# The count stage of a two-layer graph kernel: accumulator adds on GpSimd, key one-hots alone on VectorE

## The chip, the cores and the metric

One core of a Trainium2 chip runs the whole kernel as one program. The metric is the device time of one execution in microseconds. The engines are named as in the profile: PE (TensorE), DVE (VectorE), ACT (ScalarE), POOL (GpSimd) and SP (SyncE, which here only starts DMAs). A name with a q behind it (DVEq, POOLq) is the sequencer of that engine, which handles register loads, waits and loops.

## The reference

There are 3125 nodes with 64 features and 103125 edges (two directions of 50000 random edges, and a loop at each node), sorted by destination, each with one of 32 types. Two graph layers follow each other:

```python
# layer 0: two hops with the symmetric norm, a linear map, relu, residual, layernorm
deg = segment_sum(ones, col); norm = rsqrt(deg)[row] * rsqrt(deg)[col]
for _ in range(2):
    h = segment_sum(norm[:, None] * h[row], col)
x = layernorm(x + relu(h @ W.T + b))
# layer 1: messages by relation, mean over the in-degree, self term, residual, layernorm
rel_weight = einsum('rb,bio->rio', coeff, basis)
for r in range(32):
    out = out.at[dst].add((x[src] @ rel_weight[r]) * (edge_type == r)[:, None])
x = layernorm(x + out / max(in_degree, 1) + x @ self_weight + bias)
```

## The kernel before

The two hops of layer 0 are done with a dense matrix of edge counts, `adj`, of 128 partitions by 25 by 3144 fp16 in SBUF: a source node is written as `hi * 125 + lo`, and `adj[lo, hi, n]` is the number of edges from it to node n. Partition 125 collects the in-degree. The **count stage** builds this matrix, and it is the stage that the change touches. After it come the hops (products with slices of `adj`, L804) and the message stage of layer 1 (L835 onward), which takes most of the rest of the time.

The edges are cut into NG = 202 groups of 512 (J = 4 tiles of 128). As destinations are sorted, the edges of one group fall into a window of W = 18 neighbouring nodes; a group's window starts at a base node that the kernel works out at run time and keeps in the table `bases`. With these data one pass over the 202 groups is enough. For each group g:

- SP loads the group's terms, and PE makes the distances to `lo` with four small matmuls (`distance`, L721); ACT turns them into the lo one-hots (`one_hot`, L476).
- DVE makes four key one-hots, one a tile, by comparing `iota_k` with the tile's column of `keys`, 128x450 fp16 to fp16 (`one_hots`, L992). It works AHEAD = 3 groups ahead, with four buffers `ohk`.
- PE multiplies the two one-hots, four matmuls with 450 columns, into one bank of PSUM (`window`, L729).
- ACT copies the bank to one of four fp16 buffers `kept` (`keep_window`, L481).
- DVE adds `kept` to the 25 pieces of 18 columns of `adj` that the window covers, in place (`add_window`, L1002). Windows of neighbouring groups overlap, so each add waits until the one ahead of it has ended (`win_free`). The base is read into registers of DVE (`bases_of`, L996), four at a time in the steady loop and one at a time for the last six groups.

ACT may overwrite `kept[s]` when the add four groups back has ended; PE may overwrite a PSUM bank when its window four groups back has been kept. POOL zeroes parts of `adj` before the stage (the memsets L379, L381, L384) and has nothing to do in it. The order on each engine is written out by hand with semaphores: `key_ready` (DVE's one-hots), `win_done` (PE), `win_kept` (ACT), `win_free` (the adds). After the loop DVE moves the keys and bases on for a next pass (L1019, L1020), and `counts_done` (L1023) lets the hops' preparation start.

Of the kernel before, what the change touches and what calls it, by code (L numbers as in the profile page):

```python
# [24 lines left out]
N, D, E, R, B = 3125, 64, 103125, 32, 30  # L25
LO, HI = 125, 25
# [3 lines left out]
NG = -(-E // GE)  # L30
# [3 lines left out]
AHEAD = 3  # L34
STEADY = (NG - AHEAD) // 4
NQUAD = NG // 4
ONE = LO
W = 18
# [40 lines left out]
class SumSignals:  # L79


    def __init__(self, sem, name):
        self.made = sem(name + "_made")
        self.stored = sem(name + "_stored")
        self.iota = sem(name + "_iota")
        self.idx_ready = sem(name + "_idx_ready")
        self.taken = sem(name + "_taken")
        self.got = [sem(f"{name}_got{i}") for i in range(4)]
        self.apart = sem(name + "_apart")
        self.oh_ready = sem(name + "_oh_ready")  # L90
        self.done = sem(name + "_done")
        self.free = sem(name + "_free")
        self.acc = sem(name + "_acc")
        self.step = sem(name + "_step")
        self.shift = sem(name + "_shift")
        self.spread = sem(name + "_spread")
# [27 lines left out]
def build(nc, x, src, dst, typ, w, b, basis, coeff, selfw, bias, out):  # L124
    fp32, i32 = mybir.dt.float32, mybir.dt.int32
    fp16 = mybir.dt.float16
    ALU, ACT, AX = mybir.AluOpType, mybir.ActivationFunctionType, mybir.AxisListType
    ctx = ExitStack()
    with ctx:
# [3 lines left out]
        def sem(name):  # L133
            return ctx.enter_context(nc.semaphore(name))
# [7 lines left out]
        adj = sb("adj", [P, HI, ND], fp16)  # L142
# [84 lines left out]
        kept = [u2[:, 2 * J * (KW + P):2 * J * (KW + P) + KW], u0[:, 2 * J * KW:2 * J * KW + KW], kept3[:, :], u3[:, 0:KW // 2].bitcast(fp16)]  # L227
# [7 lines left out]
        bases, columns, firsts = tabl[0:1, :], tabl[32:33, :], tabl[64:65, :]  # L235
        cnts = sb("cnts", [1, 2], fp32)
        passes = sb("passes", [1, 3], i32)
# [32 lines left out]
        keys_made, keys_transposed, keys_copied, bases_transposed, tables_made, counts_zeroed = (sem(n) for n in ("keys_made", "keys_transposed", "keys_copied", "bases_transposed", "tables_made", "counts_zeroed"))  # L270
        key_ready, win_done, win_free, win_kept = (sem(n) for n in ("key_ready", "win_done", "win_free", "win_kept"))
        terms_constants_set, terms_made, terms_stored, terms_begun, lo_distance = (sem(n) for n in ("terms_constants_set", "terms_made", "terms_stored", "terms_begun", "lo_distance"))
        terms_loaded = [sem(f"terms_loaded{s}") for s in range(4)]
        degrees_product, counts_done, hop1_operand_ready, hop_product, hop_read, hop2_operand_ready, variance_ready, root_ready = (sem(n) for n in ("degrees_product", "counts_done", "hop1_operand_ready", "hop_product", "hop_read", "hop2_operand_ready", "variance_ready", "root_ready"))
        x1_ready, x1_transposed, x1T_copied, self_product, self_kept, parts_ready, rows_stored = (sem(n) for n in ("x1_ready", "x1_transposed", "x1T_copied", "self_product", "self_kept", "parts_ready", "rows_stored"))
# [3 lines left out]
        EDGE = [SumSignals(sem, n) for n in ("deg", "hop1", "hop2")]  # L279
# [11 lines left out]
        def _(sp):  # L291
# [36 lines left out]
            many = sp.value_load(passes[0:1, 2:3], min_val=0, max_val=1)  # L328
            for k, features in ((DEG, ones), (HOP1, prop), (HOP2, prop)):
                with sp.If(many != 0):  # L330
                    sp.wait_ge(EDGE[k].made, 1)
                    sp.dma_start(feature_dram.rearrange("(h l) d -> l h d", l=LO), features[0:LO, :, :]).then_inc(EDGE[k].stored, 16)
                    sp.wait_ge(EDGE[k].stored, 16)

# [22 lines left out]
        def _(pool):  # L357
# [25 lines left out]
            pool.wait_ge(terms_made, 1)  # L383
            pool.memset(zero_lists[0], 0.0).then_inc(counts_zeroed, 1)  # L384

            def gather_all(S, rows_of):

                m2 = pool.value_load(passes[0:1, 1:2], min_val=1, max_val=N)
                with pool.Fori(0, m2) as v:
                    def gather(g, s):  # L390
                        pool.wait_ge(S.idx_ready, v * NG + g + 1)
                        pool.sem_inc(S.taken, 1)
                        for j in range(J):
                            pool.indirect_dma_start(got[:, s, j, :], None, rows_of,
                                                    bass.IndirectOffsetOnAxis(ap=idx[:, s, j:j + 1], axis=0)).then_inc(S.got[s], 16)

                    with pool.Fori(0, NQUAD) as i:
                        for s in range(4):
                            gather(i * 4 + s, s)
                    for s in range(2):  # L400
                        gather(NQUAD * 4 + s, s)
# [6 lines left out]
            many = pool.value_load(passes[0:1, 2:3], min_val=0, max_val=1)  # L408
            for S in EDGE:
                with pool.If(many != 0):  # L410
                    pool.wait_ge(S.made, 1)
                    pool.iota(iota_2, [[1, KW2]], base=0, channel_multiplier=0, allow_small_or_imprecise_dtypes=True).then_inc(S.iota, 1)
                    pool.wait_ge(S.stored, 16)
                    gather_all(S, feature_dram)
# [18 lines left out]
        def _(act):  # L433
# [96 lines left out]
            many = act.value_load(passes[0:1, 2:3], min_val=0, max_val=1)  # L530
            for k in (DEG, HOP1, HOP2):
                with act.If(many != 0):
                    act.wait_ge(EDGE[k].made, 1)
                    number_all(EDGE[k])
                    if k == DEG:
                        act.wait_ge(degrees_redone, 1)
                        act.activation(dinv[:], deg[:], ACT.Sqrt).then_inc(roots_redone, 1)
                if k == DEG:

                    for c, (a, z) in enumerate(HALVES):  # L540
                        act.wait_ge(features_scaled, c + 1)
                        act.copy(split1[0:LO, a:z, 0:D], prop[0:LO, a:z, :]).then_inc(first_part_made, 1)

                if k == HOP1:
                    for n in range(4):
                        act.wait_ge(rel_product, 5)
                        act.copy(relF[0:D, :].rearrange("i (r o) -> i o r", r=R)[:, 16 * n:16 * (n + 1), :], ps[0:D, 4 + n, :].rearrange("i (o r) -> i o r", r=R)).then_inc(rel_copied, 1)
# [110 lines left out]
        def _(pe):  # L658
# [129 lines left out]
            def edge_by_edge(k):  # L788
                with pe.If(many != 0):
                    pe.wait_ge(EDGE[k].shift, 1)  # L790
                    pe.matmul(ps[:, 3, 0:GP], onesrow, shift_row, start=True, stop=True).then_inc(EDGE[k].spread, 1)
                    pe.wait_ge(EDGE[k].made, 1)
                    add_up_all(EDGE[k])
                    pe.wait_ge(EDGE[k].shift, 2)

            edge_by_edge(DEG)

# [102 lines left out]
        def _(dve):  # L900
# [81 lines left out]

            m1 = dve.value_load(passes[0:1, 0:1], min_val=1, max_val=N)
            dve.wait_ge(constants_made, 2)
            dve.wait_ge(counts_zeroed, 14)
            dve.wait_ge(xw_product, 7)
            dve.wait_ge(terms_stored, 16 * STORED)
            dve.sem_inc(win_free, 4)
            with dve.Fori(0, m1) as v:
                def one_hots(g, s):  # L990
                    for j in range(J):
                        last = dve.tensor_scalar(ohk[s][:, j, :], iota_k[:], keys[:, j, bass.ds(g, 1)], None, ALU.is_equal)  # L992
                    last.then_inc(key_ready, 1)

                def bases_of(g, n):
                    return nc.values_load_multi_w_load_instructions(bases[0:1, bass.ds(g, n)], engines=[mybir.EngineType.DVE], min_val=0, max_val=N)[1]  # L996

                def add_window(g, s, done, base):
                    dve.wait_ge(win_kept, done + 4)  # L999
                    dve.wait_ge(win_free, done + 3)  # L1000
                    a = adj[:, :, bass.ds(base, W)]
                    dve.tensor_tensor(a, a, kept[s].rearrange("p (h n) -> p h n", h=HI), ALU.add).then_inc(win_free, 1)  # L1002

                for g in range(AHEAD):
                    one_hots(g, g)
                with dve.Fori(0, STEADY) as i:
                    for s in range(4):
                        g = i * 4 + s
                        one_hots(g + AHEAD, (s + AHEAD) % 4)
                        if s == 0:  # L1010
                            base = bases_of(g, 4)
                        add_window(g, s % 4, v * NG + g + 1, base[s])
                for g in range(4 * STEADY, NG):
                    base, = bases_of(g, 1)
                    if g + AHEAD < NG:
                        one_hots(g + AHEAD, (g + AHEAD) % 4)
                    add_window(g, g % 4, v * NG + g + 1, base)

                dve.tensor_scalar(keys, keys, -float(KW), None, ALU.add).then_inc(next_windows_set, 1)  # L1019
                dve.tensor_scalar(bases, bases, float(W), float(N), ALU.add, ALU.min).then_inc(next_windows_set, 1)  # L1020
                dve.wait_ge(next_windows_set, v * 2 + 2)
            step(dve.memset(deg[:], 1.0))
            dve.nop().then_inc(counts_done, 1)  # L1023

# [63 lines left out]
            def edge_by_edge(k, use):  # L1088


                with dve.If(many != 0):
# [18 lines left out]
                    then(dve.memset(acc, 0.0))  # L1110
                    if k == DEG:
                        then(dve.memset(ones, 1.0))
                    dve.nop().then_inc(S.made, 1)
                    sum_all(S)
                    then(dve.tensor_copy(columns, columns_kept))
                    use(then)
# [182 lines left out]
```

## Time and profile before

| what | value |
|---|---|
| median of 3 runs | 1902.58 us |
| lowest and highest run | 1896.03 and 1910.47 us |
| the profiled execution, whole | 1902.86 us |
| its span in the trace | 1901.1 us |
| mean granted TensorE clock | 0.823 of full speed |
| PE busy | 1402.6 us (74%) |
| DVE busy | 930.7 us (49%) |
| ACT busy | 761.6 us (40%) |
| POOL busy | 700.0 us (37%), all but some 16 us of it the gathers of the message stage |

The profile is of one execution. Its page gives busy time by engine, the span in 40 slices, the chain of work that ended last, and the costliest groups of instructions; the trace answers closer questions: groups of instructions in a stretch, the waits, the instructions in order of time, and the busy time and granted clock of each stretch. Full speed of the granted clock is 2.4 GHz; 0.50 is the lower level, 1.2 GHz. The count stage runs from about 44 to 349 us.

### The profile page before, as it was taken

Reading aid. Unit: us, or ns where it says so; the run is one execution under the profiler, and the core shown is the slowest. Engines: PE = TensorE matmul, PEld = TensorE weight load, DVE = VectorE, ACT = ScalarE, POOL = GpSimd, SP = SyncE. Lnnn points to the kernel's source line nnn. Section 1 sums busy time; section 2 is a strip of 40 time slices with the busy share of each in tenths; the row PEclk is TensorE's granted clock in tenths of the full one; section 3 lists DMA queues with packets and bytes.
Section 4 is the critical chain, followed back from the end, with each engine's and each line's share of the span. In section 5 each row is a group of like instructions: output and inputs, shape, how many; then the busy total and the mean of one; then the engine's idle time right before and its main releaser. Section 6 shows DMA issues by size and latency. Waiting matters only on the chain.

```text
span 1901.1 us, 39466 instructions
## 1 busy us (share of the span) xinstructions
PE 1402.6 (74%) x12560; PEld 1050.4 (55%) x12560; DVE 930.7 (49%) x3052; ACT 761.6 (40%) x1212; POOL 700.0 (37%) x601
## 2 busy tenths in 40 slices
PE   5888888696527777777777777777777777777795
PEld 4333333485316556555556556655665566666685
DVE  7888888556604333333333333333333333333364
ACT  6666666201204333333333333333333333333352
POOL 3000000000174455555554555555455534445320
PEclk8999999799858778777877788777778877777788
DMA  2000000100111001000100100010100100001000
GB/s 62 2 2 2 2 2 2 16 14 11 46 36 27 26 25 26 25 25 25 26 25 24 25 25 25 25 25 24 25 25 25 25 24 25 25 24 25 13 6 18
DMA packets 39776, 40.75 MB, mean 21 GB/s; under 512 B 25323, under 2 KB 25932, under 8 KB 39657
## 3 DMA queue, kind: packets, MB, share of 16 engines
q0 software_dynamic: 18432, 18.91, 4.8%
q1 hardware_dynamic: 18007, 20.33, 3.9%
q10 hardware_dynamic: 3282, 0.82, 0.2%
q8 instruction: 29, 0.48, 0.1%
q14 instruction: 26, 0.21, 0.0%
HBM read 36.94 MB, written 2.39 MB: 21 GB/s over the span
## 4 chain that ended last, share of the span: by engine, by line
PE 54%; issue 22%; DVE 11%; DVEq 5%; another core or an unknown queue 3%; ACT 3%; DMA 1%; ACTq 0%; SPq 0%
PE ps L864 22%; PE ps L872 16%; PE ps L850 11%; DVE u L992 4%; DVE adj L1002 2%; DVEq L996 2%; PE ps L804 2%; ACT adj L601 2%; DVEq L992 1%; PE ps L862 1%; PE ps L781 1%; PE ps L692 1%; DVEq L999 1%; DMA xs<-in_x 1%
## 5 line engine op out<-in xcount | busy, mean ns | idle before, releaser
L423 POOL DMA_INDIRECT adj<-x_rows,idx x576 | 683.2, 1186 | 775.3 <-ACT idx L575 610.2
L1209 DVE TENSOR_SCALAR adj<-adj,u 125x1024 f16<-125x1024 f16 x580 | 260.4, 486 | 813.0 <-PE ps L864 419.8
L864 PE MATMUL ps<-u,adj 125*128 125x128 f16 x5800 | 463.4, 239 | 175.7 <-issue 172.0
L864 PEld LDWEIGHTS ps<-u,adj 125*128 125x128 f16 x5800 | 398.2, 108 | 232.7 <-issue 219.3
L872 PE MATMUL ps<-adj,u 128*64 128x126 f32 (+1 forms) x1856 | 298.7, 321 | 105.6 <-issue 103.6
L872 PEld LDWEIGHTS ps<-adj,u 128*64 128x64 f32 x1856 | 260.6, 166 | 153.2 <-issue 151.1
L582 ACT COPY adj<-ps 128x576 f32<-128x576 f32 x202 | 129.8, 643 | 533.3 <-PE ps L850 451.7
L850 PE MATMUL ps<-adj 128*128 128x288 f16 x1616 | 262.5, 308 | 81.6 <-issue 53.6
L850 PEld LDWEIGHTS ps<-adj 128*128 128x128 f16 x1616 | 154.4, 102 | 164.5 <-issue 90.1
L1199 DVE TENSOR_SCALAR adj<-u,key 128x576 f16<-128x576 f16 x808 | 240.6, 368 | 2.4 <-DVE adj L1189 0.7
L597 ACT ACTIVATE adj<-adj 125x1024 f16<-125x1024 f16 x145 | 153.2, 1057 | 209.3 <-remote 147.8
L729 PE MATMUL ps<-u 128*128 128x450 f16 x808 | 189.7, 356 | 50.8 <-ACT u L476 42.8
L992 DVE TENSOR_SCALAR u<-iota_k,u 128x450 f16<-128x450 f16 x808 | 215.8, 333 | 0.9 <-issue 0.9
L594 ACT ACTIVATE adj<-adj,u 125x1024 f16<-125x1024 f16 x145 | 166.0, 1145 | 0.1
L476 ACT ACTIVATE u<-ps 128x500 f16<-128x500 f32 x202 | 119.1, 590 | 97.8 <-PE ps L729 97.5
L729 PEld LDWEIGHTS ps<-u 128*128 128x128 f16 x808 | 65.7, 97 | 119.0 <-ACT u L476 49.8
L405 POOL IOTA u<- 128x576 f16 x1 | 0.6, 612 | 327.1 <-DVEq L1084 327.1
L721 PEld LDWEIGHTS ps<-u 5*128 5x128 f16 x808 | 45.1, 93 | 77.4 <-issue 77.4
L804 PE MATMUL ps<-u,adj 125*125 125x128 f16 x1250 | 78.9, 224 | 4.2 <-issue 2.4
L1002 DVE TENSOR_TENSOR adj<-adj,u 128x450 f16 x152 | 64.1, 421 | 36.0 <-issue 32.3
L481 ACT CAST u<-ps 128x450 f16<-128x450 f32 x152 | 80.4, 529 | 1.1 <-PE ps L729 1.1
L804 PEld LDWEIGHTS ps<-u,adj 125*125 125x125 f16 x1250 | 78.0, 141 | 4.6 <-issue 4.4
(170 smaller groups left out, 610.9 us busy)
## 6 DMA issues: line engine op xcount, KB each, us to landing
adj<-in_src SPq DMA_DIRECT2D x29, 448.0 KB
adj<-x_rows,idx POOLq DMA_INDIRECT x576
u<-lo_terms SPq DMA_DIRECT2D x202, 3.0 KB
adj<-in_src SPq DMA_DIRECT2D x29, 52.0 KB
lo_terms<-u SPq DMA_DIRECT2D x2, 384.0 KB
xs<-in_x ACTq DMA_DIRECT2D x1, 700.0 KB
x_rows<-u SPq DMA_DIRECT2D x25, 28.0 KB
u<-u SPq DMA_DIRECT2D x1, 512.0 KB, 4.3
```

The source lines that it names most:

```text
L423: pool.indirect_dma_start(got16[:, s, j, :], None, x1_rows, bass.IndirectOffsetOnAxis(ap=idx[:, s, j:j + 1], axis=0)).then_inc(MSG.got[s], 16)
L582: act.copy(sums[:, z, :, k * W:(k + 1) * W].rearrange("p r (h n) -> p r h n", h=2), ps[:, 2 * o:2 * o + 2, 0:HZ].rearrange("p h (n r) -> p ...
L594: act.activation(apart_3[0:LO, (z * NMA + a) % 2, :], picks16[0:LO, z, :], ACT.Abs, scale=-1.0, bias=nodes_at[0:LO, h:h + 1]).then_inc(MSG ...
L597: act.activation(masks[0:LO, (z * HI + h) % RING, :], apart_3[0:LO, (z * NMA + a) % 2, :], ACT.Relu, scale=-1.0, bias=1.0).then_inc(MSG.ac ...
L729: last = pe.matmul(ps[:, s, 0:KW], ohl[:, s % 2, j, :], ohk[s][:, j, :], start=(j == 0), stop=(j == J - 1))
L804: last = pe.matmul(ps[0:LO, n % 2, 0:2 * D], adj[0:LO, h, q * LO:(q + 1) * LO], parts[0:LO, h, :], start=(h == 0), stop=(h == HI - 1))
L850: last = pe.matmul(ps[:, 2 * o + h, 0:HZ], rows_at[:, j, :], oh3[:, t, j, h * HZ:(h + 1) * HZ], start=(j == 0), stop=(j == J - 1))
L864: last = pe.matmul(ps[:, 5 + c // J, c % J * P:(c % J + 1) * P], masks[0:LO, (z * HI + h) % RING, c * P:(c + 1) * P], split1[0:LO, h, :], ...
L872: last = pe.matmul(ps[0:D, 4 + 3 * z, 0:n * W], relF[:, r * D:(r + 1) * D], sums[:, z, r, 0:n * W], start=(r == 0), stop=(r == R - 1))
L992: last = dve.tensor_scalar(ohk[s][:, j, :], iota_k[:], keys[:, j, bass.ds(g, 1)], None, ALU.is_equal)
L1199: last = dve.tensor_scalar(oh3[:, t, j, :], iota_3, key3[:, j, bass.ds(g, 1)], None, ALU.is_equal)
L1209: dve.tensor_scalar(masks[0:LO, (z * HI + h) % RING, :], picks16[0:LO, z, :], nodes_at[0:LO, h:h + 1], None, ALU.is_equal).then_inc(MSG.dv ...
```

## The change

GpSimd takes over the in-place adds of the kept windows, and with them the load of each window's base from the table. Its loop has one base load for each group, then waits for `win_kept` (the group's window is in `kept`) and for `win_free` (the add ahead of it has ended), then adds. DVE's loop keeps the key one-hots alone. Since DVE no longer waits for kept windows, it waits for `win_done` of the group whose buffer it writes next. It waits for the last add behind its loop, before it moves keys and bases on, and POOL waits for that (`next_windows_set`) ahead of a next pass. The rest of the diff takes one semaphore's duty over to another in a path for nodes with very many edges that these data do not take.

```diff
@@ gpsimd, behind the memset of L384
+            pool.wait_ge(tables_made, 1)
+            m1 = pool.value_load(passes[0:1, 0:1], min_val=1, max_val=N)
+            pool.wait_ge(counts_zeroed, 14)
+            with pool.Fori(0, m1) as v:
+                def add_window(g, s):
+                    base = nc.values_load_multi_w_load_instructions(bases[0:1, bass.ds(g, 1)], engines=[mybir.EngineType.Pool], min_val=0, max_val=N)[1][0]
+                    pool.wait_ge(win_kept, v * NG + g + 5)
+                    pool.wait_ge(win_free, v * NG + g + 4)
+                    a = adj[:, :, bass.ds(base, W)]
+                    pool.tensor_tensor(a, a, kept[s].rearrange("p (h n) -> p h n", h=HI), ALU.add).then_inc(win_free, 1)
+
+                pool.wait_ge(next_windows_set, v * 2 + 1)
+                pool.sem_inc(adds_begun, 1)
+                with pool.Fori(0, NQUAD) as i:
+                    for s in range(4):
+                        add_window(i * 4 + s, s)
+                for g in range(4 * NQUAD, NG):
+                    add_window(g, g % 4)
@@ vector
-            dve.wait_ge(counts_zeroed, 14)
             dve.wait_ge(xw_product, 7)
             dve.wait_ge(terms_stored, 16 * STORED)
             dve.sem_inc(win_free, 4)
+            dve.sem_inc(next_windows_set, 1)
             with dve.Fori(0, m1) as v:
-                def bases_of(g, n):
-                    return nc.values_load_multi_w_load_instructions(bases[0:1, bass.ds(g, n)], engines=[mybir.EngineType.DVE], min_val=0, max_val=N)[1]
-
-                def add_window(g, s, done, base):
-                    dve.wait_ge(win_kept, done + 4)
-                    dve.wait_ge(win_free, done + 3)
-                    a = adj[:, :, bass.ds(base, W)]
-                    dve.tensor_tensor(a, a, kept[s].rearrange("p (h n) -> p h n", h=HI), ALU.add).then_inc(win_free, 1)
-
                 for g in range(AHEAD):
                     one_hots(g, g)
                 with dve.Fori(0, STEADY) as i:
                     for s in range(4):
                         g = i * 4 + s
+                        dve.wait_ge(win_done, v * NG + g + 4)
                         one_hots(g + AHEAD, (s + AHEAD) % 4)
-                        if s == 0:
-                            base = bases_of(g, 4)
-                        add_window(g, s % 4, v * NG + g + 1, base[s])
-                for g in range(4 * STEADY, NG):
-                    base, = bases_of(g, 1)
-                    if g + AHEAD < NG:
-                        one_hots(g + AHEAD, (g + AHEAD) % 4)
-                    add_window(g, g % 4, v * NG + g + 1, base)
+                for g in range(4 * STEADY, NG - AHEAD):
+                    dve.wait_ge(win_done, v * NG + g + 4)
+                    one_hots(g + AHEAD, (g + AHEAD) % 4)
+                dve.wait_ge(win_free, v * NG + NG + 4)
```

## Rows read from the trace of the kernel before

**Rows 1.** Busy time by engine, granted clock: the count stage, and its first 6 us
```profile
core 0: us, PE busy (x) PEld busy (x) DVE busy (x) ACT busy (x) POOL busy (x), PEclk, DMA share, GB/s
44.00:349.00 305.00, 253.55 (x1604) 109.54 (x1604) 268.02 (x1011) 205.97 (x405) 0.00 (x0) 0.99 0.01 2
...
44.00:50.00 6.00, 4.54 (x17) 1.67 (x18) 5.43 (x21) 2.79 (x6) 0.00 (x0) 0.50 0.00 1
```

**Rows 2.** Groups of instructions, 44 to 349 us (busy, mean ns, idle before)
```profile
L992 DVE TENSOR_SCALAR u<-iota_k,u 128x450 f16<-128x450 f16 x808 | 215.8, 333 | 0.9 <-issue 0.9
L729 PE MATMUL ps<-u 128*128 128x450 f16 x808 | 189.7, 356 | 50.8 <-ACT u L476 42.8 <-issue 0.7
L476 ACT ACTIVATE u<-ps 128x500 f16<-128x500 f32 x202 | 119.1, 590 | 97.8 <-PE ps L729 97.5 <-DVEq L988 0.2
...
L1002 DVE TENSOR_TENSOR adj<-adj,u 128x450 f16 x152 | 64.1, 421 | 36.0 <-issue 32.3 <-ACT u L481 2.1 <-DVE adj L1002 1.6
...
L1002 DVE TENSOR_TENSOR adj<-adj,kept 128x450 f16 x50 | 20.8, 416 | 0.7 <-ACT kept L481 0.7
```

**Rows 3.** Who waited for whom, 44 to 349 us (total us, times, longest)
```profile
ACT u L476 <- PE ps L729: 97.5, 200, 1.9
...
DVE adj L1002 <- issue: 32.3, 47, 0.8
```

**Rows 4.** In order of time, 200 to 206 us (start, us, instruction)
```profile
200.48 0.50 DVE L1002 TENSOR_TENSOR adj<-adj,u 128x450 f16 x1 [0.71 <-issue]
...
202.12 1.07 DVE L992 TENSOR_SCALAR u<-iota_k,u 128x450 f16<-128x450 f16 x4
...
203.11 0.38 DVE L1002 TENSOR_TENSOR adj<-adj,kept 128x450 f16 x1
...
203.41 1.07 DVE L992 TENSOR_SCALAR u<-iota_k,u 128x450 f16<-128x450 f16 x4
```

**Rows 5.** The adds of line 1002: ns min/median/max, first and last start
```profile
L1002 DVE TENSOR_TENSOR adj<-adj,u x152: 380/418/509, 48.4 to 348.7; 128x450 f16 x152
```

**Rows 6.** Page, costliest groups: other fp16 compares of DVE
```profile
L1209 DVE TENSOR_SCALAR adj<-adj,u 125x1024 f16<-125x1024 f16 x580 | 260.4, 486 | 813.0 <-PE ps L864 419.8
...
L1199 DVE TENSOR_SCALAR adj<-u,key 128x576 f16<-128x576 f16 x808 | 240.6, 368 | 2.4 <-DVE adj L1189 0.7
```

**Rows 7.** In order of time, 6 to 38 us: DVE beside the memsets of POOL
```profile
7.28 4.49 POOL L379 MEMSET adj<- 128x4800 f32 x1
7.73 1.22 DVE L914 TENSOR_REDUCE sm<-adj 128x2 f32<-128x1024 f32 x1
...
10.11 1.68 DVE L917 TENSOR_SCALAR sm<-sm 128x2 f32<-128x2 f32 x1
...
11.83 0.17 DVE L918 TENSOR_SCALAR sm<-sm 128x2 f32<-128x2 f32 x1
...
34.34 1.83 DVE L968 TENSOR_SCALAR passes<-cnts 1x2 int32<-1x2 f32 x1
34.35 1.81 POOL L384 MEMSET adj<- 128x2048 f32 x1 [8.57 <-PE ps L708]
```

**Rows 8.** Groups of POOL by shape (busy, mean ns): its nearest operations
```profile
L370 POOL IOTA iota_k<- 128x450 f16 x1 | 0.5, 503 | 0.0
L365 POOL TENSOR_SCALAR_AFFINE_SELECT ident<-ident 128x128 f32<-128x128 f32 x1 | 0.3, 286 | 0.2 <-POOL ident L363 0.2
```

**Rows 9.** POOL in order of time, 0 to 44 us: one that waits for another
```profile
2.40 0.21 POOL L363 MEMSET ident<- 128x128 f32 x1
2.87 0.29 POOL L365 TENSOR_SCALAR_AFFINE_SELECT ident<-ident 128x128 f32<-128x128 f32 x1 [0.25 <-POOL ident L363]
```

**Rows 10.** One register load on the sequencer of POOL (line 417)
```profile
L417 POOLq TENSOR_LOAD <-passes x1: 313/313/313, 509.0 to 509.0; - x1
L417 POOLq FUSED_REGOPS  x1: 169/169/169, 509.3 to 509.3; - x1
```

**Rows 11.** In order of time, 38 to 52 us: PE's first windows
```profile
45.46 1.66 PE L729 MATMUL ps<-u 128*128 128x450 f16 x4 [2.92 <-ACT u L476]
...
47.58 1.68 PE L729 MATMUL ps<-u 128*128 128x450 f16 x4
```

More of the change, by code:

```diff
@@ L82, in __init__ @@
     def __init__(self, sem, name):
-        self.made = sem(name + "_made")
         self.stored = sem(name + "_stored")
@@ L272, in build @@
         terms_constants_set, terms_made, terms_stored, terms_begun, lo_distance = (sem(n) for n in ("terms_constants_set", "terms_made", "terms_stored", "terms_begun", "lo_distance"))
+        adds_begun = sem("adds_begun")
         terms_loaded = [sem(f"terms_loaded{s}") for s in range(4)]
@@ L330, in _ @@
                 with sp.If(many != 0):
-                    sp.wait_ge(EDGE[k].made, 1)
+                    sp.wait_ge(EDGE[k].shift, 2)
                     sp.dma_start(feature_dram.rearrange("(h l) d -> l h d", l=LO), features[0:LO, :, :]).then_inc(EDGE[k].stored, 16)
@@ L410, in _ @@
                 with pool.If(many != 0):
-                    pool.wait_ge(S.made, 1)
+                    pool.wait_ge(S.shift, 2)
                     pool.iota(iota_2, [[1, KW2]], base=0, channel_multiplier=0, allow_small_or_imprecise_dtypes=True).then_inc(S.iota, 1)
@@ L532, in _ @@
                 with act.If(many != 0):
-                    act.wait_ge(EDGE[k].made, 1)
+                    act.wait_ge(EDGE[k].shift, 2)
                     number_all(EDGE[k])
@@ L791, in edge_by_edge @@
                     pe.matmul(ps[:, 3, 0:GP], onesrow, shift_row, start=True, stop=True).then_inc(EDGE[k].spread, 1)
-                    pe.wait_ge(EDGE[k].made, 1)
+                    pe.wait_ge(EDGE[k].shift, 2)
                     add_up_all(EDGE[k])
-                    pe.wait_ge(EDGE[k].shift, 2)
+                    pe.wait_ge(EDGE[k].shift, 3)
             edge_by_edge(DEG)
@@ L1008, in _ @@
                         g = i * 4 + s
+                        dve.wait_ge(win_done, v * NG + g + 4)
                         one_hots(g + AHEAD, (s + AHEAD) % 4)
-                        if s == 0:
-                            base = bases_of(g, 4)
-                        add_window(g, s % 4, v * NG + g + 1, base[s])
-                for g in range(4 * STEADY, NG):
-                    base, = bases_of(g, 1)
-                    if g + AHEAD < NG:
-                        one_hots(g + AHEAD, (g + AHEAD) % 4)
-                    add_window(g, g % 4, v * NG + g + 1, base)
+                for g in range(4 * STEADY, NG - AHEAD):
+                    dve.wait_ge(win_done, v * NG + g + 4)
+                    one_hots(g + AHEAD, (g + AHEAD) % 4)
+                dve.wait_ge(win_free, v * NG + NG + 4)
                 dve.tensor_scalar(keys, keys, -float(KW), None, ALU.add).then_inc(next_windows_set, 1)
                 dve.tensor_scalar(bases, bases, float(W), float(N), ALU.add, ALU.min).then_inc(next_windows_set, 1)
-                dve.wait_ge(next_windows_set, v * 2 + 2)
+                dve.wait_ge(next_windows_set, v * 2 + 3)
             step(dve.memset(deg[:], 1.0))
@@ L1112, in edge_by_edge @@
                         then(dve.memset(ones, 1.0))
-                    dve.nop().then_inc(S.made, 1)
+                    dve.nop().then_inc(S.shift, 1)
                     sum_all(S)
```

## The prediction

> **What bounds the kernel now.** I read the page first for the span (1901.1 us) and the place of the count stage, then the busy time of each engine in the stage's stretch. The stage is 305 us, and in it DVE is busy for 268.02, PE for 253.55, ACT for 205.97 and POOL for nothing, at a granted clock of 0.99 [rows 1]. For one of the 202 windows that is DVE 1.33, PE 1.26 and ACT 1.02 us. The groups of the stretch say what DVE does: 808 key one-hots of 333 ns mean, 152 + 50 = 202 adds of about 420 ns [rows 2]. Beside them DVE stands idle for 32.3 us with no releaser but its own issue, 47 times, nearly once for each load of four bases [rows 3]. Busy and this idle time are 300 of the 305 us, so DVE sets the pace. ACT waits for PE for 97.5 us and is not the bound.
>
> Two steps in order of time show the pace. Four one-hots start at 202.12, the add at 203.11, the next one-hots at 203.41: 0.99 us for the one-hots and 0.30 for the add, 1.29 in all, and every fourth window has 0.71 us more ahead of its add [rows 4], or 0.18 a window: 1.47. From the first add to the last, 48.4 to 348.7 [rows 5], there are 201 steps of 1.494 us. I use 1.49.
>
> **What is removed from DVE.** The adds (0.30 a window) and the base loads (0.16 to 0.18). DVE alone would then need 0.99 to 1.07 us a window. The new wait of DVE on `win_done` costs nothing by itself: it asks for PE's window g-1, while the removed add of window g-1 waited for the later copy of that window by ACT; behind it in DVE's queue stand only one-hots. The dropped wait on the zeroing gains nothing that I can see, as DVE makes the last of these memsets itself, just ahead.
>
> **What is added on POOL: the add itself.** The trace has no two-input operation of POOL. The nearest rows are an iota with the same output of 128x450 fp16, 503 ns, and a select that reads and writes 128x128 in 286 ns [rows 8]. The lower end is the iota, 0.50 us: it only writes, and the add cannot do less than write as much. By the select's rate, 286/128 = 2.23 ns an element, 450 elements take 1.01 us. An upper end is three streams (two read, one written) at the iota's rate, 3 x 0.50 = 1.5 us. The add reads and writes as the select does, so I take 1.0 us, and keep 0.5 and 1.5. The Trainium skill (GPSIMD Engine Reference, section "Performance versus the Vector engine") gives 4497 ns for a tensor_tensor add of 2048 fp32 columns; scaled to 450 columns it would make the estimate 0.99 us. No run here shows it yet.
>
> **Added on POOL: loads and waits.** A register load there takes 0.31 + 0.17 us [rows 10]. It stands ahead of the waits, so it runs on the sequencer while the add before it runs, and costs nothing as long as that add takes more than 0.5 us; otherwise up to 0.5 us a window. The wait for the previous add can't be hidden: where one POOL instruction waits for another, 0.25 us pass [rows 9]. Alone, POOL would thus take 1.0 + 0.25 = 1.25 us a window. Behind the waiting add stand only further adds; the gathers that use this queue come over 100 us after the stage. ACT waits for an add only when four kept windows are full, and PE only behind that.
>
> **Where the two engines meet.** This decides the case. The key one-hots are of a fast kind: 450, 576 and 1024 columns take 333, 368 and 486 ns [rows 2, 6], so 448 more columns cost 118 ns, 0.26 ns a column. The fp16 adds of 450 columns need 420. Before the stage, DVE's single-input operations meet memsets of POOL [rows 7]. POOL's memset of L384 runs from 34.35 to 36.16. DVE's tensor_scalar of two elements on one partition starts at 34.34 and ends at 36.17. The tensor_scalar of 128x2 at 10.11 takes 1.68 us and ends at 11.79, beside a memset that ends at 11.77; its like right after takes 0.17. But the tensor_reduce at 7.73, inside that same memset, takes 1.22 us for 1024 columns and is not held. So a tensor_scalar of DVE does not run beside a POOL operation that is under way: one waits for the end of the other, whole. The Trainium skill (SBUF — State Buffer, section "Who interferes with whom") says the same of a DVE operation in a two-port mode, tensor_scalar among them: whichever starts first holds the shared pair of ports for its whole instruction and the other fully blocks. By these rows that rule holds here for memsets; no row has a two-input POOL operation.
>
> If the add behaves as the memset does, one-hots and adds exclude each other in time. A window then costs their sum. The one-hots count 1.07 us (the four of rows 4 with the tail of the last, since nothing can overlap it), the add 1.0, and of the 0.25 us between dependent adds DVE can use about half for a one-hot, so 0.13 stays. The sum is 1.07 + 1.0 + 0.13 = 2.20 us, against 1.49. The stage changes by 202 x (2.20 - 1.49) = +143 us. The last add ends the stage with 1.0 us in place of 0.4, about +1. What is saved (0.30 + 0.18 on DVE) is in the difference already.
>
> PE also stands closer than it looks. At the lower clock (0.50 in the first 6 us [rows 1]) a window's four matmuls start at 45.46 and the next at 47.58 [rows 11], 2.12 us a window with the small matmuls. Should the granted clock of the stage fall from 0.99 to that level, this alone adds nothing, as 2.12 is under 2.20. If both alternate, perhaps 0.1 to 0.2 us more a window, which goes to the range. Later stages keep their work and their time.
>
> Against the profiled execution the time is 1902.9 + 143 + 1 = 2047 us; that execution lies within 0.3 us of the median of the runs, 1902.6. I forecast 2046 us.
>
> **Rivals.**
> - *The add does not hold off the one-hots* (the faster side). POOL alone sets the pace: 1.25 us, or 1.30 with some jitter, gives 202 x (1.30 - 1.49) = -38, 1865 us. It decides from a POOL step under 1.49 us, an add under 1.24. For it: only memsets are seen in conflict. Against it: those are whole-instruction holds, and the add writes SBUF as they do, and reads it as well. If the two exclude each other, it takes an add under 1.49 - 1.07 = 0.42 us to gain, less than the iota needs. Chance 10%.
> - *No exclusion but a slow add*, 1.5 + 0.25 = 1.75 us: +53, 1956 us. For it: no two-input row bounds the add. Chance 5%.
> - *Exclusion with a quick add*: 0.50 + 1.07 + 0.13 = 1.70 us, +42, 1945 us; with all gaps hidden 1.57 and +16, 1919. For it: the same-width iota. Against it: an add must read twice as well. Chance 7%.
> - *Exclusion with a slow add*: 1.5 + 1.07 + 0.25 = 2.82 us, +269, 2172 us. Chance 8%.
> - *The clock falls and PE sets the pace* at 2.12 us: +127, 2030 us. It looks like the forecast in time; a clock near 0.50 and a PE without gaps would tell it. Chance 10%.
>
> **How the numbers follow.** The forecast itself has 60%; its own range is adds of 0.85 to 1.3 us, so 2015 to 2110. The range that should hold the time 8 times in 10 takes in the quick add and the slower clock and stops short of the slowest add: 1935 to 2120. Differences of about 1% (19 us) are what a measurement of this kernel can tell from no change. Faster by over 1%: the first rival, 10%. Within 1%: the edge between the rivals (an add near 0.5 with all gaps hidden), 3%. Slower: 87%.
>
> **What would show it.** For the forecast: the stage lasts some 445 us, POOL busy for about 202 us or more of it, one-hots whose longest duration is near an add's (1 us and more) where the median before was 332 ns, ACT waiting for POOL's add, and PE's share near a half. If the one-hots keep 333 ns in all 808 and the stage shrinks to 263 us, there is no exclusion and the forecast is wrong at its central step. If POOL's add is not near 1.0 us alone, the size is wrong and not the mechanism. A clock near 0.5 in the stage speaks for the PE rival.

## The result, and the profile after

The changed kernel takes 1955.41 us (median of 10 runs), the one before 1897.18 us (10 runs): the ratio is 1.0287, 95% interval 1.0245 to 1.0328. Slower was forecast, but 144 us slower (2046 us, range 1935 to 2120), and it is 54 us by the ratio and 58 us by the medians. The direction and the place were right; the size is off by more than a factor of two. Every ratio here compares fast runs with fast runs, as some executions of the kernel before fell into a slower state.

The stretches of the trace after show where the time went. The columns are those of [rows 1].

```profile
44.00:391.00 347.00, 271.59 (x1604) 113.92 (x1604) 342.28 (x804) 204.57 (x404) 212.67 (x201) 0.92 0.01 2
391.00:1947.00 1556.00, 1123.05 (x10837) 924.98 (x10837) 631.02 (x1993) 526.24 (x781) 661.90 (x581) 0.79 0.10 24
```

The count stage is 347 us where it was 305 [rows 1], and DVE is busy for 342.28 of them although it has lost its 202 adds. What follows takes 1556 us, against 1552 (1901 - 349) before, so that 42 of the 46 us by which the span has grown lie in the stage.

The groups of instructions, 44 to 420 us, answer to [rows 2]:

```profile
L1011 DVE TENSOR_SCALAR u<-iota_k,u 128x450 f16<-128x450 f16 x804 | 342.6, 506 | 2.8 <-PE ps L748 2.5
L748 PE MATMUL ps<-u 128*128 128x450 f16 x808 | 208.9, 384 | 76.6 <-ACT u L495 75.7 <-issue 0.7
L395 POOL TENSOR_TENSOR adj<-adj,u 128x450 f16 x152 | 161.3, 1061 | 94.6 <-ACT u L500 80.3 <-POOL adj L395 14.3
L495 ACT ACTIVATE u<-ps 128x500 f16<-128x500 f32 x201 | 118.5, 590 | 139.9 <-PE ps L748 139.9
...
L395 POOL TENSOR_TENSOR adj<-adj,kept 128x450 f16 x50 | 52.3, 1047 | 48.7 <-ACT kept L500 46.4 <-POOL adj L395 2.3
```

The same one-hots last 506 ns in the mean, not 333, and DVE stands idle ahead of them for 2.8 us in all. DVE is still the bound, by slower instructions and not by waits. POOL's adds last 1.06 us and mostly wait for ACT: POOL is not the bound. The single instructions say what a mean of 506 is made of (duration min/median/max in ns, first and last start in us):

```profile
L1011 DVE TENSOR_SCALAR u<-iota_k,u x808: 322/328/1132, 42.7 to 388.7; 128x450 f16<-128x450 f16 x162
...
L395 POOL TENSOR_TENSOR adj<-adj,u x152: 969/1004/5326, 47.0 to 391.3; 128x450 f16 x152
L395 POOL TENSOR_TENSOR adj<-adj,kept x50: 970/978/3436, 51.2 to 387.0; 128x450 f16 x50
```

The median one-hot is as quick as ever; some last as long as an add. The mean of 506 ns less the median of 328, over 804 of them, is 143 us, or 0.71 us for each of the 202 windows: about one one-hot a window is held for the length of an add. In the trace 196 of the 808 last over 0.46 us.

From the first start of a one-hot to the last (807 of them, 201.75 windows) a window takes 1.715 us, and 1.493 before, counted in the same way. All steps a window below are counted so. In order of time (two narrow stretches near 202 us), one of the long ones and the add beside it:

```profile
201.98 1.04 DVE L1011 TENSOR_SCALAR u<-iota_k,u 128x450 f16<-128x450 f16 x1
...
201.85 1.03 POOL L395 TENSOR_TENSOR adj<-adj,u 128x450 f16 x1 [0.18 <-POOL adj L395]
```

The one-hot starts 0.13 us behind the add and ends at 203.02, 0.14 us after the add's end at 202.88. It is held, but it loses only 1.04 - 0.33 = 0.71 us to an add of 1.03. Among the waits (44 to 405 us) POOL stands behind ACT, and ACT hardly behind POOL:

```profile
ACT u L495 <- PE ps L748: 139.9, 195, 2.2
...
POOL adj L395 <- ACT u L500: 80.3, 88, 11.7
...
POOL adj L395 <- ACT kept L500: 46.4, 38, 2.2
...
POOL adj L395 <- POOL adj L395: 16.7, 76, 0.3
...
ACT u L500 <- POOL adj L395: 0.9, 3, 0.5
```

### The profile page after: what moved, and what is told of

Its sections match the earlier page's. It is cut to its first block, busy times and chain, and to the rows that moved or that the text cites. A ratio compares the mean times of both kernels' runs of the same rounds, so it can differ in the third digit from the quotient of the medians.

```text
span 1947.0 us, 40075 instructions
## 1 busy us (share of the span) xinstructions
PE 1419.8 (73%) x12560; PEld 1059.4 (54%) x12560; DVE 1008.2 (52%) x2850; ACT 761.5 (39%) x1212; POOL 890.6 (46%) x804
## 4 chain that ended last, share of the span: by engine, by line
PE 64%; issue 19%; ACT 6%; another core or an unknown queue 5%; DVE 4%; DMA 1%; POOL 0%; DVEq 0%; ACTq 0%; SPq 0%; POOLq 0%
PE ps L883 21%; PE ps L891 15%; PE ps L869 11%; PE ps L748 10%; ACT u L495 3%; PE ps L823 2%; PE ps L740 2%; ACT adj L620 1%; PE ps L800 1%; PE ps L881 1%; PE ps L711 1%; DMA xs<-in_x 1%; DVE u L1190 0%; DVE u L1165 0%
## 5 line engine op out<-in xcount | busy, mean ns | idle before, releaser
L442 POOL DMA_INDIRECT adj<-x_rows,idx x576 | 660.0, 1146 | 791.7 <-ACT idx L594 623.9
L883 PE MATMUL ps<-u,adj 125*128 125x128 f16 x5800 | 470.4, 240 | 199.9 <-issue 197.0
L883 PEld LDWEIGHTS ps<-u,adj 125*128 125x128 f16 x5800 | 403.5, 109 | 260.2 <-issue 246.1
L891 PE MATMUL ps<-adj,u 128*64 128x126 f32 (+1 forms) x1856 | 286.0, 317 | 88.9 <-issue 87.9
L1011 DVE TENSOR_SCALAR u<-iota_k,u 128x450 f16<-128x450 f16 x808 | 343.6, 505 | 2.8 <-PE ps L748 2.5
L748 PE MATMUL ps<-u 128*128 128x450 f16 x808 | 208.9, 384 | 76.6 <-ACT u L495 75.7
L395 POOL TENSOR_TENSOR adj<-adj,u 128x450 f16 x152 | 161.3, 1061 | 94.6 <-ACT u L500 80.3
L740 PE MATMUL ps<-u 5*128 5x125 f16 x808 | 83.3, 226 | 1.4 <-DVEq L997 1.4
```

The lines of the kernel that those rows point to most:

```text
L442: pool.indirect_dma_start(got16[:, s, j, :], None, x1_rows, bass.IndirectOffsetOnAxis(ap=idx[:, s, j:j + 1], axis=0)).then_inc(MSG.got[s], 16)
L740: last = pe.matmul(ps[:, 4 + s, j * LO:(j + 1) * LO], terms[:, s, j * P:(j + 1) * P], rule, start=True, stop=True)
L748: last = pe.matmul(ps[:, s, 0:KW], ohl[:, s % 2, j, :], ohk[s][:, j, :], start=(j == 0), stop=(j == J - 1))
L883: last = pe.matmul(ps[:, 5 + c // J, c % J * P:(c % J + 1) * P], masks[0:LO, (z * HI + h) % RING, c * P:(c + 1) * P], split1[0:LO, h, :], ...
L891: last = pe.matmul(ps[0:D, 4 + 3 * z, 0:n * W], relF[:, r * D:(r + 1) * D], sums[:, z, r, 0:n * W], start=(r == 0), stop=(r == R - 1))
```

## The experiments

The theories: **A**, a fast one-hot that meets a POOL instruction is held until that ends, because both go through a port that only one of them can have; **B**, POOL's loop of loads, waits and signals costs the time; **C**, TensorE's clock does (0.92 in the stage, not 0.99); **D** and **E**, the two engines disturb each other whatever the mode of the one-hots, or because both handle `adj` and `kept`. Each run is compared with the kernel before on the same chip, where that one's median was 1878 to 1882 us.

### The adds left out

```diff
-                    pool.tensor_tensor(a, a, kept[s].rearrange("p (h n) -> p h n", h=HI), ALU.add).then_inc(win_free, 1)
+                    pool.sem_inc(win_free, 1)
```

> The changed kernel with the add itself left out (so adj stays zero); POOL keeps its base loads, waits and signals. Theory A (a one-hot that meets an add on POOL is held until the add ends, and this sets the pace): with no add all 808 one-hots take about 0.33 us, DVE needs 0.99 us a window, and the stage falls from 347 us to the next bound, PE and ACT with 1.2 to 1.3 us a window, 243 to 263 us; the kernel is 84 to 104 us faster than the change, 40 to 60 faster than before. Theory B (POOL's loop of load, wait and signal is what costs): the stage stays near 347 us, as the loop is still there. Theory C (TensorE's granted clock, 0.92 in the stage after against 0.99, costs the time): the stage comes near the 305 us of before at most.

1817.96 us, ratio 0.9667 (0.9614 to 0.9719). The groups, 43 to 440 us:

```profile
L1011 DVE TENSOR_SCALAR u<-iota_k,u 128x450 f16<-128x450 f16 x808 | 217.7, 335 | 25.3 <-PE ps L748 3.1
L748 PE MATMUL ps<-u 128*128 128x450 f16 x808 | 193.3, 362 | 0.9 <-ACT u L495 0.9
```

The stage's stretch, with the columns of [rows 1]:

```profile
43.00:291.00 248.00, 246.31 (x1616) 108.62 (x1616) 219.46 (x810) 204.22 (x404) 0.00 (x0) 0.97 0.01 3
```

The one-hots last 335 ns in the mean again, and PE is busy for 246 of 248 us: PE is the floor, at 1.20 us a window. The loop with its loads and waits is still there, so B falls. This run does not test C by itself, as its clock is 0.97. C falls by the changed kernel, where DVE is the bound and waits for PE for 2.5 us in all, and by its repeat below, where the clock is nearer to that of before and a window takes as long.

### Half of each add

```diff
-                    pool.tensor_tensor(a, a, kept[s].rearrange("p (h n) -> p h n", h=HI), ALU.add).then_inc(win_free, 1)
+                    a, half = a[:, :, 0:W // 2], kept[s].rearrange("p (h n) -> p h n", h=HI)[:, :, 0:W // 2]
+                    pool.tensor_tensor(a, a, half, ALU.add).then_inc(win_free, 1)
```

> The changed kernel with half of each add left out: 25 x 9 of 25 x 18 columns are added (adj is incomplete). Theory A with the size read from the changed kernel's trace: an add of D us holds one one-hot for D - 0.31 us beyond its 0.33 (1.03 us gives 0.72), so a window costs DVE 0.985 + (0.5 - 0.31) = 1.18 us; the floor of PE and ACT (1.2 to 1.3) then sets the pace, stage 245 to 265 us. The longest one-hots are near 0.55 us. Sum of whole durations as forecast (1.07 + 0.5 + 0.13 = 1.70 a window) would give 343 us. Theory B: POOL's loop goes from 1.21 to about 0.7 us a window, which changes nothing, 347 us.

1858.24 us, ratio 0.9884 (0.9843 to 0.9925).

```profile
L1012 DVE TENSOR_SCALAR u<-iota_k,u 128x450 f16<-128x450 f16 x808 | 274.7, 420 | 2.0 <-PE ps L749 1.8
...
L396 POOL TENSOR_TENSOR adj<-adj,u 128x225 f16 x152 | 107.1, 704 | 118.6 <-ACT u L501 117.7 <-POOL adj L396 0.9
```

1.37 us a window; 1.18, or the floor, was expected. The half add lasts at least 0.62 us by itself and 0.70 in the mean, not the 0.5 that I had put in. With it the rule holds: 4 x 0.246 + (0.69 - 0.31) = 1.36, where 0.69 is the mean over all 202 adds (139.02 us busy in the stage). The sum of whole durations as forecast, with 0.69 in it, would be 1.07 + 0.69 + 0.13 = 1.89.

### One-hots through one port

```diff
-        iota_k = sb("iota_k", [P, KW], fp16)
+        iota_k = sb("iota_k", [P, HI, W + 2], fp16)
-            pool.iota(iota_k[:], [[1, KW]], base=0, ...
+            pool.iota(iota_k[:, :, 0:W], [[W, HI], [1, W]], base=0, ...
-    last = dve.tensor_scalar(ohk[s][:, j, :], iota_k[:], keys[...], None, ALU.is_equal)
+    last = dve.tensor_scalar(ohk[s][:, j, :], iota_k[:, :, 0:W], keys[...], None, ALU.is_equal)
```

The source is read as 25 rows of 18 with a gap, the destination as one run of 450. Nothing else is changed, and all the work is done.

> The changed kernel, all adds in place; iota_k is laid out as 25 rows of 18 with a pitch of 20, so that the source and the destination of a one-hot differ in their outermost count and the compare should run at 2 columns a cycle through one port. A one-hot should start every 0.36 us (0.246 now, 0.26 ns a column more for half the rate). Theory A (the hold comes from the fast mode's second port): no one-hot is held, none near 1.05 us; a window costs 4 x 0.36 = 1.45 us, stage 293 us, 54 us less than the change and about 12 less than before. If the hold comes from any use of SBUF by the two engines at once (theory D), the slower one-hots are held as well: 1.45 + 0.7 = 2.15 us a window, 434 us.

1865.88 us, ratio 0.9917 (0.989 to 0.9944): 3.6% below the changed kernel's ratio, and 0.8% below the kernel before.

```profile
L1011 DVE TENSOR_SCALAR u<-iota_k,u x808: 432/438/449, 43.7 to 331.8; 128x450 f16<-128x450 f16 x162
L395 POOL TENSOR_TENSOR adj<-adj,u x152: 971/977/1002, 48.3 to 334.2; 128x450 f16 x152
```

Each one-hot is 0.11 us longer, and none is held: 449 ns is the longest of 808. The adds are all 0.97 to 1.00 us, where the changed kernel had up to 5.3. Both engines still handle the same tiles at the same time, so D falls: the hold needs the fast mode. A window takes 1.43 us, as expected (1.45). The Trainium skill (SBUF — State Buffer, section "Who interferes with whom") states this too: a VectorE instruction with at most one SBUF input and outside the two-port modes does not contend with GpSimd. This trace agrees, with 0 of 808 held. That the fast mode takes a port which POOL needs is theory A's account; the runs show the slower rate and the end of the hold, and not the port itself.

### The same one-hots in the kernel before

The same diff on the kernel before, adds on DVE.

> The kernel before with the one-hots of the one-port layout, adds still on DVE: what the slower compares cost by themselves. All theories: 4 x 0.36 + 0.30 + 0.18 = 1.92 us a window, stage 388 us, about 83 us slower than before. If a one-hot starts every 0.25 us still, the layout has not changed the mode, and the run with it on the changed kernel says nothing.

1930.5 us, ratio 1.028 (1.0243 to 1.0317), 1.73 us a window where 1.92 was expected. The mode did change, and slower one-hots alone cost 0.23 us a window, so that what the last run won comes from the end of the hold and not from the layout. What I missed: the stall behind the base loads is gone.

```profile
L1002 DVE TENSOR_TENSOR adj<-adj,u 128x450 f16 x152 | 64.0, 421 | 1.6 <-DVE adj L1002 1.6
```

36.0 us of idle time ahead of the adds [rows 2] have become 1.6. It seems that the four longer one-hots cover the loads; the sum without a stall, 4 x 0.355 + 0.30 = 1.72, fits the 1.73.

### An instruction of POOL that only writes, in place of the add

```diff
-                    pool.tensor_tensor(a, a, kept[s].rearrange("p (h n) -> p h n", h=HI), ALU.add).then_inc(win_free, 1)
+                    pool.sem_inc(adds_begun, 1)
+                    pool.iota(scratch[:], [[1, 512]], base=0, channel_multiplier=0, ...).then_inc(win_free, 1)
```

Room for the tile `scratch` is made as described in the next section.

> The changed kernel with each add left out (adj stays zero) and in its place an iota of POOL that only writes, 128x512 fp16 into a tile that nobody else uses, about 0.56 us. Theory A (a port that both engines go through): one one-hot in each window is held for about 0.56 - 0.3 = 0.26 us, so some 200 of the 808 last 0.55 to 0.65 us; 1.24 us a window, stage 251 us against the 243 us without adds. Theory E (the hold comes from reading, or from adj and kept being used by several engines at once): no one-hot is longer than 0.35 us and the stage is as without adds.

1847.53 us, ratio 0.9837 (0.9788 to 0.9886), 1.33 us a window against 1.20 without it; 1.24 was expected.

```profile
L1013 DVE TENSOR_SCALAR u<-iota_k,u x808: 318/326/757, 43.2 to 311.5; 128x450 f16<-128x450 f16 x162
L397 POOL IOTA scratch<- x202: 557/620/1337, 47.3 to 313.7; 128x512 f16 x101
```

The longest one-hots last 757 ns, and the group's mean is 412: they are held by an instruction that reads nothing and writes a tile of its own. E falls. By the rule, 0.985 + (0.63 - 0.31) = 1.31, where 0.63 is the iota's mean. It lasts 0.62 us in the median and not 0.56 as at the least, and up to 1.34, so it seems to wait for a one-hot at times in its turn.

### Two and three one-hots through one port

A second, padded copy of the iota is kept, and a part of the four one-hots reads it (in the first of these runs `1 <= j < 4`). To make room, five small tiles that are used only behind the stage move into a part of `u0` that is free by then.

```diff
-    last = dve.tensor_scalar(ohk[s][:, j, :], iota_k[:], keys[...], None, ALU.is_equal)
+    last = dve.tensor_scalar(ohk[s][:, j, :], iota_p[:, :, 0:W] if 2 <= j < 4 else iota_k[:], keys[...], None, ALU.is_equal)
```

> The changed kernel with three of the four one-hots of a window (tiles 1 to 3) read from a second, padded copy of iota_k, which makes them run through one port (0.355 us each), and one in the fast mode (0.246). Theory A: an add (0.98 us) that starts behind the fast one-hot ends before the next fast one comes, 3 x 0.355 = 1.07 us later, so that few one-hots are held: 0.246 + 1.07 = 1.31 us a window, stage 265 us, about 40 us less than before, 1840 us where the kernel before has 1878. If adds fall at any time beside the fast one-hots (no settling into step), about three in four of them hold one for some 0.4 us: 1.6 us a window, stage 325 us. Theory D (any use at the same time costs): near 347 us.

> As the run with three one-port one-hots, with two (tiles 2 and 3). Theory A: the add (0.98 us) starts behind the second fast one-hot and outlasts the two one-port ones (0.71 us), so the next fast one is held for 0.98 - 0.71 = 0.27 us less the 0.2 to 0.3 that a hold hides, about 0.05: 2 x 0.246 + 0.71 + 0.05 = 1.25 us a window if they keep step, 253 us; near 1.45 if they don't, 293 us.

Three: 1845.75 us, ratio 0.9819 (0.9779 to 0.9859), 1.32 us a window (1.31 expected). Two: **1831.4 us, ratio 0.9726 (0.9668 to 0.9785)**, 1.25 us a window, as expected. With two, the instructions of the two lines (ns min/median/max, first and last start):

```profile
L1013 DVE TENSOR_SCALAR u<-iota_k,u x404: 324/333/1059, 42.8 to 294.3; 128x450 f16<-128x450 f16 x135
L1013 DVE TENSOR_SCALAR u<-iota_p,u x404: 427/432/442, 43.3 to 294.9; 128x450 f16<-128x450 f16 x135
...
L397 POOL TENSOR_TENSOR adj<-adj,u x152: 971/1038/1063, 47.2 to 299.2; 128x450 f16 x152
```

In order of time, from 200.3 us:

```profile
200.32 0.99 POOL L397 TENSOR_TENSOR adj<-adj,u 128x450 f16 x1 [0.26 <-POOL adj L397]
200.37 0.79 DVE L1013 TENSOR_SCALAR u<-iota_p,u 128x450 f16<-128x450 f16 x2
...
201.08 0.61 DVE L1013 TENSOR_SCALAR u<-iota_k,u 128x450 f16<-128x450 f16 x2
...
201.48 1.04 POOL L397 TENSOR_TENSOR adj<-adj,u 128x450 f16 x1 [0.17 <-POOL adj L397]
...
201.61 0.79 DVE L1013 TENSOR_SCALAR u<-iota_p,u 128x450 f16<-128x450 f16 x2
```

The engines fall into step. The add runs beside the two one-port one-hots and reaches a little into the first fast one, and the next add begins at 201.48, shortly before the fast one-hots end. The step from 200.37 to 201.61 is 1.24 us, near PE's floor of 1.20. POOL is now at its limit too, as nearly all adds follow one another without any other wait; the waits from 44 to 300 us say so:

```profile
POOL adj L397 <- POOL adj L397: 36.8, 187, 0.3
```

Of 202 adds 187 wait only for the one ahead of them: 1.02 us for an add (206.84 us busy) and some 0.2 us between two. This version does all the work and beats both kernels.

### The same four in another order

```diff
-    ... iota_p[:, :, 0:W] if 2 <= j < 4 else iota_k[:] ...
+    ... iota_p[:, :, 0:W] if j % 2 else iota_k[:] ...
```

> The same four one-hots as in the run with two one-port ones (two fast, two one-port; 1.20 us of DVE's own time a window), in the order fast, one-port, fast, one-port in place of fast, fast, one-port, one-port. Theory A: the add needs about 1.0 us free of fast one-hots and finds one 0.355 us after it starts, which it holds for 1.02 - 0.31 - 0.355 = 0.35 us: 1.20 + 0.35 = 1.55 us a window, stage 313 us, some 60 us more than the other order (1.25 a window); about 200 one-hots of the fast kind last 0.6 to 0.75 us. If the order does not matter (only the amount of one-port work does), 1.25 us a window and 253 us.

1955.09 us, ratio 1.0377 (1.0255 to 1.0498), 1.76 us a window: the gain is gone, and the order is all that was changed. The two kinds of one-hots (ns min/median/max):

```profile
L1013 DVE TENSOR_SCALAR u<-iota_k,u x404: 319/332/1119, 42.6 to 397.1; 128x450 f16<-128x450 f16 x135
L1013 DVE TENSOR_SCALAR u<-iota_p,u x404: 428/433/443, 42.9 to 397.8; 128x450 f16<-128x450 f16 x135
```

Two adds and the one-hots beside them, in order of time:

```profile
205.19 0.97 POOL L397 TENSOR_TENSOR adj<-adj,u 128x450 f16 x1 [1.11 <-ACT u L502]
205.25 1.05 DVE L1013 TENSOR_SCALAR u<-iota_k,u 128x450 f16<-128x450 f16 x1
206.22 0.43 DVE L1013 TENSOR_SCALAR u<-iota_p,u 128x450 f16<-128x450 f16 x1
206.38 0.97 POOL L397 TENSOR_TENSOR adj<-adj,u 128x450 f16 x1 [0.22 <-POOL adj L397]
206.57 0.92 DVE L1013 TENSOR_SCALAR u<-iota_k,u 128x450 f16<-128x450 f16 x1
```

In one and the same kernel only the fast kind (`iota_k`) is held, up to 1119 ns; the one-port kind (`iota_p`) never lasts over 443. The direction was as expected and the size was not: 1.55 was expected. An add does not always begin just behind a fast one-hot. At 205.19 it begins just ahead of one and holds it for 0.72 us, twice the 0.35 that I had put in.

In this stage the granted clock was 0.82 (0.96 with two in the other order), and PE was busy for 295 of 347 us. How much of the 1.76 that explains is in DVE's row, 42 to 400 us:

```profile
L1013 DVE TENSOR_SCALAR u<-iota_k,u 128x450 f16<-128x450 f16 x404 | 232.2, 575 | 10.6 <-PE ps L750 10.6
```

The fast one-hots last 575 ns in the mean, 98 us over their median in all, or 0.49 us a window; DVE waits for PE for 10.6 us, or 0.05 a window. With DVE's own 1.20 that is 1.74 of the 1.76. So the holds are the cost, and the waits for a slower PE are not. Whether the slower clock also moves the adds to where they hold more is not shown.

### Single base loads in the kernel before

```diff
                         g = i * 4 + s
+                        base, = bases_of(g, 1)
                         one_hots(g + AHEAD, (s + AHEAD) % 4)
-                        if s == 0:
-                            base = bases_of(g, 4)
-                        add_window(g, s % 4, v * NG + g + 1, base[s])
+                        add_window(g, s % 4, v * NG + g + 1, base)
```

> The kernel before, adds on VectorE, with one base loaded ahead of each window's one-hots in place of four every fourth window. What is to be learned: how much of the 1.49 us a window is the 0.71 us stall behind the four loads, and whether it can be had without POOL. The six last windows of the kernel before load so already, and three of their steps are 1.29 to 1.31 us. Expected: 1.30 us a window, stage 263 to 268 us, 37 to 42 us less than before. If a load costs DVE its time wherever it stands, 1.49 us stays and so does the time.

1905.35 us, ratio 1.012 (1.008 to 1.0159): 1.2% slower, 1.64 us a window where 1.30 was expected. The loads on DVE's sequencer (line 996), and of the waits from 44 to 345 us the one on DVE's issue:

```profile
L996 DVEq TENSOR_LOAD <-tabl x202: 299/306/327, 43.8 to 375.6; - x101
```

```profile
DVE u L992 <- issue: 37.1, 130, 0.7
```

The loads number 202 and not 55, each 0.31 us of the sequencer; the idle time has moved ahead of the one-hots and is no less. The six windows outside the loop, from which I took 1.30, have fixed addresses, while in the loop the sequencer also works out each one-hot's column. I had taken a price from rows that are not of the same kind. That this work of the sequencer makes the difference is argued; no run takes it away.

### The changed kernel again

> The changed kernel as it is, for its time on the chip on which the experiments run. Ratio to before 1.025 to 1.033, stage near 347 us, some 190 of the 808 one-hots near 1.05 us, as in its first profile.

1938.56 us, ratio 1.031 (1.0187 to 1.0434), one-hots up to 1133 ns, 1.71 us a window: on this chip, one of the two of the experiments, the change costs the same. Its stage, with the columns of [rows 1]:

```profile
44.00:391.00 347.00, 261.96 (x1604) 111.64 (x1602) 344.01 (x803) 204.58 (x404) 210.93 (x201) 0.95 0.01 2
```

The clock is 0.95 here and was 0.92 in the first profile, and a window takes 1.711 and 1.715 us: the clock does not set this time.

## Why the prediction was right or wrong

- **DVE sets the pace before, and the adds and loads leave it**: right. Without any add the stage falls to 248 us.
- **The add takes 1.0 us** on POOL: right, 0.97 us where nothing disturbs it, but in part by luck. The prediction scaled the select's rate, 2.23 ns an element, with no fixed part. That would give 0.50 us for the half add, which takes 0.62. The two lengths, 0.97 and 0.62 us for 450 and 225 columns, make it 1.6 ns a column and 0.26 us fixed (an estimate). The estimate of 0.99 us by the Trainium skill (GPSIMD Engine Reference, section "Performance versus the Vector engine") was as near, and is scaled in the same way. Register loads hidden under the add, and 0.17 to 0.27 us between dependent adds (0.25): right.
- **Fast one-hots and the add exclude each other**: right, and shown from three sides: held beside both POOL instructions that were tried, the add and an iota that reads nothing; not held without one; not held in the one-port mode.
- **"A window then costs their sum ... 1.07 + 1.0 + 0.13 = 2.20 us"**: wrong, and this is the step that failed. I summed whole durations. Measured is 1.715. Each add costs DVE its length less some 0.31 us: 1.04 - 0.33 = 0.71 for 1.03. A held one-hot starts 0.13 us into the add with nothing lost so far, and ends 0.14 us after it instead of needing its 0.33, so that 0.19 of it passes under the add: 0.13 + 0.19 = 0.32. It looks as if the exclusion covers only the stretch in which the columns stream; no run measures that stretch alone. Nor is any gap left over: the 0.2 us between adds are full of one-hots, and the one-hots count 0.985, not 1.07. That gives 0.985 + 0.72 = 1.70 for 1.715 measured. With adds of three lengths (1.03, 0.69 and the iota's 0.63 us) the rule gives 1.70, 1.36 and 1.31 for 1.715, 1.37 and 1.33; the 0.31 was read from the first, so the other two are its tests.
- **The rows had it.** In [rows 7] a tensor_scalar that takes 0.17 us alone ends 0.02 us after the memset that held it: nearly all of its fixed time had passed under the hold. In [rows 6] 0.26 ns a column is 0.12 us for 450 columns, out of a step of 0.246. I used both rows to show that there is a hold and neither for its length.
- **Slower by over 1%, 87%**: right. The range of 1935 to 2120 holds 1955. That is luck: its lower end was put there for a quick add, and the add was as long as forecast. The effect is less than half of the one forecast, and the forecast's own narrower range (2015 to 2110) does not hold it.
- **What the profile would show**: one-hots as long as an add, right. PE's share near a half: wrong, 78% (271.59 of 347). ACT waiting for POOL: wrong, 1.1 us; with a step of 1.7 and adds of 1.2 with their gap, POOL is ahead and waits for ACT.
- **The rivals**: that the add does not hold the one-hots (1865 us) falls in the changed kernel. It is what one-port one-hots bring about, 1866 us. That PE sets the pace falls with DVE's 2.8 us of idle time. Two rivals come near the measured 1955 us by their time alone, "no exclusion but a slow add" (1956) and "exclusion with a quick add" (1945). Both fall in the trace: one-hots are held, and an undisturbed add takes 0.97 us, neither 1.5 nor 0.5.

## What to carry to other kernels

Before work goes from VectorE to GpSimd, look at the mode of what stays on VectorE: instructions at the fast rate (0.26 ns an fp16 column here) were held by both GpSimd instructions tried, and here a relief of 0.48 us a window (0.30 of adds, 0.18 of loads) brought a hold of 0.72. Price a hold by the other instruction's length less what still runs beside it (0.31 us here), and not by the sum of the durations. A slower mode for some of the instructions, put together in one run as long as GpSimd's instruction, can win both: half of the one-hots in the one-port mode, in the right order, took the stage from 347 to 257 us.

## What was not expected of the hardware

The hold works the other way as well. One add of the changed kernel lasts 5.33 us, from 196.35 on, and beside it (196.4 to 201.6 us) DVE runs 20 one-hots with not a gap:

```profile
L1011 DVE TENSOR_SCALAR u<-iota_k,u 128x450 f16<-128x450 f16 x20 | 5.7, 367 | 0.0
L395 POOL TENSOR_TENSOR adj<-adj,u 128x450 f16 x1 | 5.3, 5326 | 2.3 <-ACT u L500 2.3
```

So a run of fast VectorE instructions without a gap can keep a GpSimd instruction waiting for some 4.4 us (5.33 less the 0.97 of an undisturbed add); what decides who comes first was not tried. And the order of four independent instructions on one engine, their number and kinds the same, was worth 1.76 against 1.25 us a window.
